# A gated two-layer attention block: the causal mask behind the second root, the last expert weighting behind the gates

## The chip, the cores and the metric

The kernel runs on the 8 cores of one Trainium2 chip. Each core computes one sequence of the batch, with no exchange between cores. The metric is the device time in microseconds of the slowest core of an execution; several executions are made, and a profile comes from one more. Five engines work beside one another on each core: TensorE (PE in the rows), VectorE (DVE), ScalarE (ACT), GpSimd (POOL) and SyncE (SP, which issues the loads and stores here).

## The reference

`x` is 8 sequences of 256 tokens with 128 features, `ctx` has the same shape. What is computed for one sequence:

```
x = x + tanh(g_xattn[0]) * attn0(layernorm(x), ctx, ctx)     # 16 heads, causal, no projections
x = x + tanh(g_ffn[0])   * linear_fp8(layernorm(x))          # activations rounded to fp8 by row
x = x + tanh(g_xattn[1]) * attn1(layernorm(x), ctx, wq, wk, wv, wo, rel_bias)
x = x + tanh(g_ffn[1])   * moe(layernorm(x))

def moe(x):                                  # 8 experts, the best 2 kept
    logits = x @ wg
    gates = softmax(where(top2(logits), logits, -inf))
    ev = silu(x @ w1[e]) * (x @ w3[e])       # for each expert e
    return sum_e gates[e] * ev[e]
```

## The kernel before, in words

A core splits its 256 tokens into two chunks of 128, numbered 0 and 1, and keeps everything in on-chip memory. The work is cut into small items, such as `M.0.1.3` (a maximum in layer 0, chunk 1, unit 3), and one table, TOKENS, lists all of them in one order. Each engine walks the table and takes the items that are its own: a table HOME gives the engine of each kind, and a suffix such as `@dve` moves one item to another engine. So an engine's queue is the table restricted to its items. An item waits with semaphores for the items that it reads (`done(...)` gives the semaphore and the count). There is no planner: what stands earlier in the table is issued earlier on its engine, and an engine never passes a waiting instruction.

The items that matter here:

- `q0stat.0.c` are the statistics of the first layer norm of chunk c (three steps), and `pow.0.c` takes one over the root of its variance on GpSimd (tile `rs`, the second input is `minus_half`). `q0d.c` subtracts the mean on VectorE (tile `d`).
- `k0hi`, `k0rest`, `k0mid`, `k0low` split the keys into bf16 parts; `qhi`, `qrest`, `qmid`, `qlow` do so for the queries. `qrest` writes `rq`, `k0rest` writes `rk`, `k0hi` and `k0mid` write `kx`, the others `qx` and `kx`.
- `kT` and `qT` turn these on TensorE (written to PSUM), `kc` and `qc` copy them out (tiles `kS` and `qA`). `qT.0.0.1+5` has 5 blank matmuls ahead of it (L973), which only keep TensorE busy; 8 more stand at the program's start (L1191).
- `caus` makes the causal mask on GpSimd (tile `causal`, an affine select over 128x512 bf16). The first pass of layer 0, `F.0.c.u` on TensorE, begins with a matmul that reads `causal` (L1015 for chunk 0), so it waits for `caus`. `M.0.c.u` takes the row maxima on VectorE.
- At the end, for each chunk c and each half t of four experts: `h1` and `h3` are the expert matmuls, `th` is a tanh on ScalarE, `si` and `ev` make the experts' values on VectorE (`si` reads `th` and PSUM, `ev` reads `sil` and PSUM; both appear as `probs` or `ev` in the rows).
- `lgs`, `rank`, `ge`, `gk` make the gates: `ge` is the exponential on ScalarE, `gk` the kept gate on VectorE. `gsum.c.0`, `.1`, `.2` sum the gates, take the reciprocal and scale it (tile `sc`); `rs3.c.0`, `.1`, `.2` are three tiny GpSimd steps that lead to `rsq`, which `gsum.c.2` reads.
- The two chunks are summed over experts in different ways. Chunk 0 weights the values by the gates (`gm.0.0` on ScalarE, `gm.0.1` on GpSimd, L656), then folds them in halves: `s1.0` 512 wide, `s2.0` 256 wide, `s3.0` 128 wide. Chunk 1 puts the gates on diagonals (`dg.1.0`, `dg.1.1`: eight ScalarE copies, tile `diag`) and lets TensorE do both weighting and sum (`acc.1.0`, `acc.1.1`, L1184).
- `y.c` on VectorE adds the scaled sum to the residual, and SyncE stores each chunk of `y` as soon as it is there.

The mask and the weighting have these lines:

```
elif kind == "caus":
    pool.wait_ge(sems["filled"], TOTAL["filled"])
    signal(pool.affine_select(out=causal[:, :, :], in_=causal[:, :, :], ...
```

Of the kernel before, what the change touches and what calls it, by code (L numbers as in the profile page):

```python
# [48 lines left out]
qhi.0.0@act qrest.0.0 q0stat.1.2@pool kT.0.0.1+2 qdup.0.0 k0hi.1 k0dup.1 qmid.0.0 q0d.1 kT.0.0.0 qlow.0.0 kc.0.0.1.1  # L49
k0rest.1 caus kc.0.0.0.0 rmax pow.0.1 qT.0.0.1+5 tabT qT.0.0.0 kc.0.0.1.0@dve qc.0.0.1 k1p F.0.0.2 kc.0.0.0.1@dve  # L50
qhi.0.1 k0mid.1 k0low.1 qrest.0.1 qc.0.0.0@act M.0.0.2 fv qdup.0.1 tabtr tab kT.0.1.1 kc.0.1.1.0@dve qmid.0.1@act
# [28 lines left out]
gsum.0.1 ev.0.1 gm.0.0@act rs3.0.1 h1.1.1 rs3.0.2 pow.3.1 th.1.0 rs3.1.0 lgs.1.0 lgs.1.1 nmr.1 ge.1 rank.1.0 rank.1.1  # L80
rank.1.2 rank.1.3 gsum.0.2 th.1.1 rs3.1.1 gk.1 dg.1.0 dg.1.1 h3.1.0 si.1.0 ev.1.0 si.1.1 h3.1.1 ev.1.1 gm.0.1 s1.0
s2.0@dve gsum.1.0 rs3.1.2 s3.0@dve gsum.1.1 gsum.1.2 acc.1.0 acc.1.1 y.0 y.1
""".split()
# [97 lines left out]
def gated_two_layer_kernel(nc, x, ctx_n, ctx_t, g_x, g_f, w8, w8s, b8, wq, wk, wv, wo, rel, wg, w1, w3,  # L181
# [7 lines left out]
    with ExitStack() as ctx:  # L189
# [51 lines left out]
        ev = sb("ev", [P, NT, 2, 4 * D])  # L241
# [9 lines left out]
        def done(kind, *at_):  # L251

            return sems[counter(kind, *at_)], STEPS.get(kind, 1) * PLACE[(kind, *at_)]
# [251 lines left out]
        def _(pool):  # L505
# [47 lines left out]
            for item in ORDER:  # L553
# [5 lines left out]
                elif kind == "pow":  # L559
                    i, c = at_  # L560
                    pool.wait_ge(*done(("q0stat", "x1s", "x2s", "x3s")[i], c, 2))
                    r = rs[i] if i < 3 else rh
                    signal(pool.tensor_tensor(r[:, c:c + 1], r[:, c:c + 1], minus_half[:, 0:1], ALU.pow), *item)  # L563
# [87 lines left out]
                elif kind == "gm":  # L651
                    c, t = at_
                    pool.wait_ge(*done("gk", c))
                    pool.wait_ge(*done("ev", c, t))
                    part, gate = by_expert(c, t)
                    pool.tensor_tensor(part, part, gate, ALU.mult).then_inc(sems[counter(*item)], STEPS["gm"])  # L656
# [16 lines left out]
        def _(dve):  # L673
# [144 lines left out]
            def gates(kind, c, step=0):  # L818
# [30 lines left out]
                elif kind == "gsum" and step == 1:  # L849
                    dve.wait_ge(*done("gsum", c, 0))  # L850
                    signal(v.reciprocal(gr[:, one], gs[:, one]), kind, c, step)
                elif kind == "gsum":
                    dve.wait_ge(*done("gsum", c, 1))
                    dve.wait_ge(*done("rs3", c, 2))
                    signal(v.tensor_tensor(sc[:, one], gr[:, one], rsq[:, one], ALU.mult), kind, c, step)

# [416 lines left out]
```

## Time and profile before

| what | value |
|---|---|
| executions timed | 68.33, 68.48 and 80.36 us, median 68.48 us |
| the profiled execution's own time | 68.23 us |
| span of its slowest core, first to last instruction | 66.5 us (all cores 66.3 to 66.5 us) |
| mean granted TensorE clock | 0.995 to 1.000 of full speed |
| busy share: PE, DVE, ACT, POOL | 87%, 83%, 73%, 60% |

The span is what the trace shows; the time has 1.73 us more around it (68.23 - 66.5). The kernel's two ends are where the shares say least: they average a middle in which TensorE and VectorE are both nearly full with two ends in which single short operations wait for one another. Two of the three timed executions are 0.2% apart.

### The profile page before, as it was taken

The page shows a single profiled execution, that of the slowest core. Times are in us where ns is not written, and L with a number is a line of the kernel's source. Part 1 is how long each engine was busy: PE and PEld are TensorE (multiplying, and loading weights), DVE is VectorE, ACT ScalarE, POOL GpSimd, SP SyncE. Part 2 cuts the span into 40 slices and gives each one's busy share as a digit, 9 for nine tenths or more (in the row PEclk, how much of TensorE's full clock was granted, in tenths as well). Part 3 has the DMA queues.
Part 4 walks back from the last instruction along what each step waited for, and adds up shares of the span by engine and source line. Part 5 has one row for each costly group of instructions (what it writes and reads, how often), then busy time and mean ns, then how long its engine had stood idle before and what let it go on. Part 6 is the DMA issues. An engine that isn't in the chain of part 4 may idle for free.

```text
span 66.5 us, 2020 instructions; the slowest of 8 cores (66.3 to 66.5 us)
## 1 busy us (share of the span) xinstructions
PE 57.9 (87%) x647; PEld 38.8 (58%) x648; DVE 55.2 (83%) x169; ACT 48.8 (73%) x115; POOL 39.9 (60%) x82
## 2 busy tenths in 40 slices
PE   1997688999999998997798799999999999995850
PEld 0335666785764664795467586676683558540740
DVE  4858999999998977488999999787868688999960
ACT  0857999996797995989959999765957715698600
POOL 6976518259869638144608649999977503499000
PEclk9999999999999999999999999999999999999998
DMA  0878316999930104999899986000000000000002
GB/s 0 135 175 153 62 22 57 205 218 224 266 83 14 30 0 38 142 161 293 133 198 277 156 283 235 0 0 0 10 0 0 0 0 0 10 0 5 0 0 79
DMA packets 8442, 6.09 MB, mean 92 GB/s; under 512 B 1216, under 2 KB 8384, under 8 KB 8432
## 3 DMA queue, kind: packets, MB, share of 16 engines
q1 hardware_dynamic: 8144, 5.83, 42.8%
q10 hardware_dynamic: 288, 0.13, 1.1%
q8 instruction: 6, 0.10, 0.6%
q14 instruction: 4, 0.03, 0.2%
HBM read 5.01 MB, written 0.16 MB: 78 GB/s over the span
## 4 chain that ended last, share of the span: by engine, by line
PE 54%; DVE 23%; ACT 7%; DMA 6%; issue 5%; POOL 1%; SPq 1%; DVEq 0%
PE pO L1070 9%; PE pE L1051 7%; DMA x_s<-x 6%; DVE qx L803 5%; PE pS L1028 3%; ACT probs L501 3%; PE pC L1169 3%; PE pC L1079 3%; PE pS L1018 3%; PE pS L1169 3%; PE pC L1038 3%; PE pS L1026 3%; PE pC L1175 3%; DVE probs L860 2%; PE pO L1184 2%
## 5 line engine op out<-in xcount | busy, mean ns | idle before, releaser
L803 DVE TENSOR_REDUCE qx<-pS 128x2 bf16<-128x512 f32 (+1 forms) x28 | 18.4, 688 | 1.0 <-PE pS L1028 0.6
L622 POOL TENSOR_TENSOR probs<-probs,ebias 128x512 f32<-128x512 f32 x11 | 13.7, 1275 | 1.4 <-ACT probs L501 1.4
L501 ACT ACTIVATE probs<-pE 128x512 f32<-128x512 f32 x23 | 13.3, 599 | 1.2 <-PE pE L1051 1.0
L1051 PE MATMUL pE<-qB,kS 128*128 128x128 bf16 x96 | 9.1, 220 | 0.0
L1070 PE MATMUL pO<-probs,vals 128*9 128x128 f32 x224 | 8.7, 274 | 0.2 <-POOL probs L616 0.2
L616 POOL TENSOR_SCALAR_AFFINE_SELECT probs<-probs 128x256 f32<-128x256 f32 (+1 forms) x12 | 5.8, 495 | 4.4 <-ACT probs L501 4.3
L1051 PEld LDWEIGHTS pE<-qB,kS 128*128 128x128 bf16 x96 | 6.3, 98 | 2.4 <-ACT probs L501 1.3
L1028 PE MATMUL pS<-kS,qA 128*128 128x256 bf16 x32 | 6.1, 272 | 1.1 <-DVE qx L803 0.8
L1070 PEld LDWEIGHTS pO<-probs,vals 128*9 128x9 f32 x224 | 4.8, 89 | 3.6 <-issue 2.3
L427 ACT ACTIVATE kS<-pC 64x512 bf16<-64x512 bf16 x10 | 5.9, 587 | 0.2
L563 POOL TENSOR_TENSOR rs<-rs,minus_half 128x1 f32<-128x1 f32 x6 | 3.4, 574 | 2.8 <-DVE rs L719 2.5
L427 ACT ACTIVATE o<-pO 128x256 f32<-128x256 f32 x7 | 2.7, 385 | 3.1 <-PE pO L1070 3.1
L1191 PE MATMUL pO<-blank 128*128 128x512 bf16 x8 | 3.5, 613 | 1.4 <-POOL blank L510 1.4
L1038 PE MATMUL pC<-idb,qx 128*128 128x128 bf16 x32 | 4.4, 219 | 0.0
L973 PE MATMUL pC<-blank 128*128 128x256 bf16 x26 | 4.2, 273 | 0.1
L427 ACT ACTIVATE qB<-pC 128x256 bf16<-128x256 bf16 x9 | 3.5, 386 | 0.4
L907 DVE TENSOR_TENSOR probs<-pE,ebias 128x512 f32<-128x512 f32 x5 | 3.3, 685 | 0.4 <-ACT pE L501 0.4
L501 ACT ACTIVATE pE<-pE 128x512 f32<-128x512 f32 x5 | 2.8, 586 | 0.8 <-PE pE L1051 0.8
L1028 PEld LDWEIGHTS pS<-kS,qA 128*128 128x128 bf16 x32 | 2.3, 97 | 1.9 <-DVE qx L803 1.6
L1079 PE MATMUL pC<-idf,o 128*128 128x128 f32 x16 | 3.4, 291 | 0.0
L427 ACT ACTIVATE qA<-pC 128x512 bf16<-128x512 bf16 x5 | 3.0, 595 | 0.4
L1184 PE MATMUL pO<-ev,diag 128*128 128x128 f32 x16 | 2.3, 284 | 1.0 <-DVE ev L865 1.0
(204 smaller groups left out, 145.6 us busy)
## 6 DMA issues: line engine op xcount, KB each, us to landing
ebias<-bias_by_distance SPq DMA_DIRECT2D x8, 384.0 KB, 11.5
w_s<-w SPq DMA_DIRECT2D x2, 512.0 KB, 7.7
kS<-blank SPq DMA_DIRECT2D x4, 128.0 KB, 4.8
kS<-blank SPq DMA_DIRECT2D x1, 256.0 KB, 4.5
ctxn<-ctx_n ACTq DMA_DIRECT2D x2, 64.0 KB, 3.2
x_s<-x SPq DMA_DIRECT2D x2, 64.0 KB, 3.0
ctxt<-ctx_t SPq DMA_DIRECT2D x1, 128.0 KB, 3.7
out<-y SPq DMA_DIRECT2D x2, 64.0 KB, 1.6
```

The source lines that it names most:

```text
L427: nc.scalar.activation(dst, src, ACT.Copy, scale=scale).then_inc(sems[counter(kind, *at_)], 1)
L501: nc.scalar.activation(dst, bank("G", *at_)[:, :], ACT.Exp, scale=1.0 if layer else SCALE).then_inc(sems[counter(*item)], 1)
L616: signal(pool.affine_select(out=pu, in_=pu, compare_op=ALU.is_ge, fill=0.0, base=0, pattern=[[0, HG if c == 0 else 2], [1, P]], channel_mu ...
L622: signal(pool.tensor_tensor(probs[1, c][:, u], probs[1, c][:, u], bias_of(c, u), ALU.mult), *item)
L803: signal(v.tensor_reduce(dst, bank("F", layer, c, u)[:, :].rearrange("p (n k) -> p n k", n=len(hs)), AX.X, ALU.max, negate=True), "M", lay ...
L973: mm(bank(*item)[:, 0:S], blank[:, 0:P], blank[:, 0:S], start=True, stop=True)
L1028: last = mm(dst[:, j * S:(j + 1) * S], q[:, u, :], k[:, h, :], start=True, stop=True)
L1038: last = tr(dst[:, a * P:(a + 1) * P], stack_of(qx[layer], c * H + HG * g + 2 * a), idb[:, :])
L1051: last = mm(dst[:, (2 * j + kb) * P:(2 * j + kb + 1) * P], k[:, h, tokens(kb)], q[:, u, :], start=True, stop=True)
L1070: last = mm(psum["O", 0][32 * j:32 * j + DH + 1, g * P:(g + 1) * P], vals[layer][:, kb, HG * g + j, :], src, start=(kb == 0), stop=(kb == ...
L1079: last = tr(dst[:, a * P:(a + 1) * P], o[layer][:, c, hf, a * P:(a + 1) * P], idf[:, :])
L1169: signal(mm(bank(*item)[:, :], x3T[:, tokens(c)], w1_s[:, 4 * t:4 * t + 4, :].rearrange("p e d -> p (e d)"), start=True, stop=True), *item)
```

## The change

The table of items is changed at two places, two waits are added on GpSimd, and one instruction of VectorE takes another form.

- At the start, `caus` moves behind `pow.0.1` in GpSimd's queue, and `pow.0.1` now also waits for `k0rest.1`, a VectorE item.
- At the end, `gm.0.1` also waits for `gk.1` (the gates of chunk 1), and `gm.0.1`, `s1.0`, `s2.0`, `s3.0` stand right behind it in the table. `s2.0` and `s3.0` move from VectorE to GpSimd. `rs3.1.2` stands ahead of them now, and `gsum.1.0` between the two pairs of `si` and `ev`.
- `gsum.c.2`, the product of two columns of 128x1, is written as a tensor-scalar instruction in place of a tensor-tensor one.

```diff
@@ TOKENS (start) @@
-k0rest.1 caus kc.0.0.0.0 rmax pow.0.1 qT.0.0.1+5 tabT qT.0.0.0 kc.0.0.1.0@dve qc.0.0.1 k1p F.0.0.2 kc.0.0.0.1@dve
+k0rest.1 kc.0.0.0.0 rmax pow.0.1 caus qT.0.0.1+5 tabT qT.0.0.0 kc.0.0.1.0@dve qc.0.0.1 k1p F.0.0.2 kc.0.0.0.1@dve
@@ TOKENS (end) @@
-rank.1.2 rank.1.3 gsum.0.2 th.1.1 rs3.1.1 gk.1 dg.1.0 dg.1.1 h3.1.0 si.1.0 ev.1.0 si.1.1 h3.1.1 ev.1.1 gm.0.1 s1.0
-s2.0@dve gsum.1.0 rs3.1.2 s3.0@dve gsum.1.1 gsum.1.2 acc.1.0 acc.1.1 y.0 y.1
+rank.1.2 rank.1.3 gsum.0.2 th.1.1 rs3.1.1 rs3.1.2 gk.1 gm.0.1 s1.0 s2.0 s3.0 dg.1.0 dg.1.1 h3.1.0 si.1.0 ev.1.0
+gsum.1.0 si.1.1 h3.1.1 ev.1.1 gsum.1.1 gsum.1.2 acc.1.0 acc.1.1 y.0 y.1
@@ gpsimd, pow @@
+                    if (i, c) == (0, 1):
+                        pool.wait_ge(*done("k0rest", 1))
@@ gpsimd, gm @@
+                    if (c, t) == (0, 1):
+                        pool.wait_ge(*done("gk", 1))
@@ vector, gsum step 2 @@
-                    signal(v.tensor_tensor(sc[:, one], gr[:, one], rsq[:, one], ALU.mult), kind, c, step)
+                    signal(v.tensor_scalar(sc[:, one], gr[:, one], rsq[:, one], None, ALU.mult), kind, c, step)
```

The lines of the kernel move by 2 to 4 (L544 stays, L563 becomes L565, L656 L660, L665 L669, L855 in the old numbering L859).

GpSimd's queue near the start, before: the two L563 rows are the roots of chunk 0 and chunk 1, L544 is the mask.

```order
L563 TENSOR_TENSOR rs0<-rs0,minus_half 128x1
L605 TENSOR_TENSOR kx0<-rk0,kx0 128x16x8
L568 TENSOR_SCALAR rs0<-mv0 128x1
L544 AFFINE_SELECT causal<-causal 128x512
L563 TENSOR_TENSOR rs0<-rs0,minus_half 128x1
L533 MEMSET vals0 128x32
```

GpSimd's queue at the same place in the changed kernel:

```order
L565 TENSOR_TENSOR rs0<-rs0,minus_half 128x1
L607 TENSOR_TENSOR kx0<-rk0,kx0 128x16x8
L570 TENSOR_SCALAR rs0<-mv0 128x1
L565 TENSOR_TENSOR rs0<-rs0,minus_half 128x1
L544 AFFINE_SELECT causal<-causal 128x512
L533 MEMSET vals0 128x32
```

The mask and the second root have changed places.

GpSimd's last instructions, before: L656 is the weighting, L665 the fold.

```order
L637 TENSOR_SCALAR rs3<-rh 128x1
L650 TENSOR_TENSOR nmr<-nm1,rs3 128x1
L641 TENSOR_SCALAR rsq<-rs3,half 128x1
L656 TENSOR_TENSOR ev<-ev,gk 128x512
L665 TENSOR_TENSOR ev<-ev 128x512
L644 TENSOR_TENSOR rsq<-rsq,rs3 128x1
```

GpSimd's last instructions in the changed kernel:

```order
L639 TENSOR_SCALAR rs3<-rh 128x1
L652 TENSOR_TENSOR nmr<-nm1,rs3 128x1
L643 TENSOR_SCALAR rsq<-rs3,half 128x1
L646 TENSOR_TENSOR rsq<-rsq,rs3 128x1
L660 TENSOR_TENSOR ev<-ev,gk 128x512
L669 TENSOR_TENSOR ev<-ev 128x512
L669 TENSOR_TENSOR ev<-ev 128x256
L669 TENSOR_TENSOR ev<-ev 128x128
```

Two folds are new on GpSimd, and the small step that leads to `rsq` stands ahead of the weighting.

VectorE's last instructions, before: the first L855 is `gsum.0.2`, L844 is `gk.1`, the L860 and L865 rows are the pairs of `si` and `ev` of chunk 1, the L927 rows the two folds, L959 the two results.

```order
L855 TENSOR_TENSOR sc<-gr,rsq 128x1
L844 SCALAR_TENSOR_TENSOR gk<-rank,ge 128x8
L860 SCALAR_TENSOR_TENSOR probs<-probs,pS 128x512
L865 TENSOR_TENSOR ev<-probs,pE 128x512
L860 SCALAR_TENSOR_TENSOR probs<-probs,pS 128x512
L865 TENSOR_TENSOR ev<-probs,pE 128x512
L927 TENSOR_TENSOR ev<-ev 128x256
L848 TENSOR_REDUCE gs<-gk 128x1
L927 TENSOR_TENSOR ev<-ev 128x128
L851 RECIPROCAL gr<-gs 128x1
L855 TENSOR_TENSOR sc<-gr,rsq 128x1
L959 SCALAR_TENSOR_TENSOR y<-ev,sc,x 128x128
```

VectorE's last instructions in the changed kernel:

```order
L859 TENSOR_SCALAR sc<-gr,rsq 128x1
L848 SCALAR_TENSOR_TENSOR gk<-rank,ge 128x8
L864 SCALAR_TENSOR_TENSOR probs<-probs,pS 128x512
L869 TENSOR_TENSOR ev<-probs,pE 128x512
L852 TENSOR_REDUCE gs<-gk 128x1
L864 SCALAR_TENSOR_TENSOR probs<-probs,pS 128x512
L869 TENSOR_TENSOR ev<-probs,pE 128x512
L855 RECIPROCAL gr<-gs 128x1
L859 TENSOR_SCALAR sc<-gr,rsq 128x1
L963 SCALAR_TENSOR_TENSOR y<-ev,sc,x 128x128
L963 SCALAR_TENSOR_TENSOR y<-pO,sc,x 128x128
```

The folds are gone from this queue, and the sum of the gates stands between the two pairs. ScalarE's and SyncE's queues are the same in both kernels, and TensorE's too.

## Rows read from the trace of the kernel before

**Rows 1.** The page, chain that ended last: share of the span by engine.

```profile
PE 54%; DVE 23%; ACT 7%; DMA 6%; issue 5%; POOL 1%; SPq 1%; DVEq 0%
```

**Rows 2.** Timeline, core 4, first 9.5 us: start, duration (us), engine, operation, count, idle before.

```profile
0.80 0.85 SPq L381 DMA_DIRECT2D x_s<-x  x2
3.88 0.28 DVE L901 TENSOR_SCALAR d<-x_s,mv 128x128 f32<-128x128 f32 x1
4.68 0.43 POOL L605 TENSOR_TENSOR kx<-rk,kx 128x128 bf16<-128x128 f32 x1
5.92 0.81 POOL L544 TENSOR_SCALAR_AFFINE_SELECT causal<-causal 128x512 bf16<-128x512 bf16 x1
6.14 0.67 DVE L901 TENSOR_SCALAR d<-x_s,mv 128x128 f32<-128x128 f32 x1
6.70 0.56 POOL L563 TENSOR_TENSOR rs<-rs,minus_half 128x1 f32<-128x1 f32 x1
6.95 0.28 DVE L691 TENSOR_TENSOR rk<-ctxn,kx 128x128 f32<-128x128 f32 x1
7.17 0.61 PE L999 MATMUL pS<-idb,qx 128*128 128x128 bf16 x8 [0.84 <-DVE qx L741]
8.12 0.38 PE L1015 MATMUL pS<-causal,idb 128*128 128x512 bf16 x1
```

**Rows 3.** Timeline, core 6, start and end: the same columns.

```profile
5.25 0.79 DVE L737 SCALAR_TENSOR_TENSOR rq<-d,rs,qx 128x128 f32<-128x128 f32 x1 [0.66 <-ACT qx L427]
5.25 0.64 POOL L544 TENSOR_SCALAR_AFFINE_SELECT causal<-causal 128x512 bf16<-128x512 bf16 x1
6.07 1.20 PE L973 MATMUL pS<-blank 128*128 128x256 bf16 x5
7.11 0.61 PE L999 MATMUL pS<-idb,qx 128*128 128x128 bf16 x8
8.06 0.38 PE L1015 MATMUL pS<-causal,idb 128*128 128x512 bf16 x1
...
64.15 0.35 DVE L959 SCALAR_TENSOR_TENSOR y<-pO,sc,x 128x128 f32<-128x128 f32 x1 [0.18 <-PE pO L1184]
```

**Rows 4.** Timeline, core 1, start and end: the first masked matmul and the last result.

```profile
7.86 0.38 PE L1015 MATMUL pS<-causal,idb 128*128 128x512 bf16 x1
...
63.91 0.35 DVE L959 SCALAR_TENSOR_TENSOR y<-pO,sc,x 128x128 f32<-128x128 f32 x1 [0.18 <-PE pO L1184]
```

**Rows 5.** Timeline, core 4, from 58.8 us to the last store's issue.

```profile
58.86 0.38 ACT L458 ACTIVATE ge<-lgs,nmr,rs 128x8 f32<-128x8 f32 x1
59.01 1.03 POOL L656 TENSOR_TENSOR ev<-ev,gk 128x512 f32<-128x512 f32 x1
59.05 1.01 DVE L855 TENSOR_TENSOR sc<-gr,rsq 128x1 f32<-128x1 f32 x1
59.99 0.15 DVE L844 SCALAR_TENSOR_TENSOR gk<-rank,ge 128x8 f32<-128x8 f32 x1
60.17 2.44 ACT L427 ACTIVATE diag<-idf,gk 128x128 f32<-128x128 f32 x8 [0.36 <-DVE gk L844]
60.19 1.27 POOL L665 TENSOR_TENSOR ev<-ev 128x512 f32<-128x512 f32 x1
62.09 0.69 DVE L865 TENSOR_TENSOR ev<-probs,pE 128x512 f32<-128x512 f32 x1
62.92 1.13 PE L1184 MATMUL pO<-ev,diag 128*128 128x128 f32 x8 [0.19 <-DVE ev L865]
63.55 0.16 DVE L855 TENSOR_TENSOR sc<-gr,rsq 128x1 f32<-128x1 f32 x1
63.67 0.35 DVE L959 SCALAR_TENSOR_TENSOR y<-ev,sc,x 128x128 f32<-128x128 f32 x1
64.20 0.35 DVE L959 SCALAR_TENSOR_TENSOR y<-pO,sc,x 128x128 f32<-128x128 f32 x1 [0.18 <-PE pO L1184]
64.58 0.35 SPq L381 DMA_DIRECT2D out<-y  x1
```

## The prediction

> **What bounds the kernel now.** I read the chain that ended last, for its shares; then the timelines of the two stretches that the change touches, on the slowest core and on others. The chain runs 54% through TensorE and 23% through VectorE, and 1% through GpSimd [rows 1]. So GpSimd's work matters only where it makes another engine late, and the reader should look for VectorE operations that last longer than their shape explains.
>
> There is one at each end. On core 4 the subtraction of the mean takes 0.28 us for chunk 0 and 0.67 us for chunk 1; the second one starts under the mask (GpSimd, 5.92 to 6.73 us) and ends at 6.81, right behind it [rows 2]. At the end, the product of two 128x1 columns takes 1.01 us at 59.05 and 0.16 us at 63.55; the long one starts under GpSimd's weighting (59.01 to 60.04) and ends with it [rows 5]. In both, VectorE is held until GpSimd's instruction is over. The Trainium skill (SBUF — State Buffer, Who interferes with whom) says that a VectorE instruction with two inputs in SBUF, or in a two-port mode, and a GpSimd one that reads SBUF exclude each other for a whole instruction; by that rule both rows are the same lock, and the trace agrees (1.01 against 0.16 us).
>
> What follows each hold is on the path. At the start TensorE idles 0.84 us for the last query piece, which stands behind the held operation in VectorE's queue [rows 2]. At the end `gk.1` stands behind the held product: its input `ge` was there at 59.24 (58.86 + 0.38), but it ran at 59.99, and ScalarE idled 0.36 us for it ahead of the diagonals [rows 5].
>
> A shift at the start reaches the end undiminished: the distance from the first masked matmul to the last result is 56.08 us on core 4 (64.20 - 8.12), 56.09 on core 6 and 56.05 on core 1, though the cores start 0.26 us apart [rows 2 to 5].
>
> **The end, step by step (times of core 4, before any shift from the start).** The weighting now waits for `gk.1`, so it no longer runs under the product. `gk.1` goes at about 59.28 in place of 59.99 (`ge` is done at 59.24): 0.71 us earlier. The diagonals had ScalarE free 0.36 us ahead of 60.17, so they start at 59.81 and the last ends at 62.25. The two pairs of `si` and `ev` follow `gk.1`, but the sum of the gates, about 0.1 us, stands between them, so the last `ev` comes about 0.6 us earlier, at 61.49, and ends at 62.18. Before, the last sum on TensorE started 0.14 us behind the end of that `ev` (62.09 + 0.69, then 62.92). Now the diagonals are the later input: I put the sum at 62.25 + 0.19 = 62.44, so 0.48 us earlier than 62.92, and the last result, if nothing else holds it, at 63.72.
>
> The result of chunk 0 stands ahead of it on VectorE and now waits for four GpSimd instructions in a row. Weighting from 59.50 (gk.1 ends at 59.43) for 1.03; between two dependent ones there is 0.15 us (59.01 + 1.03 = 60.04, then 60.19); the 512-wide fold 1.27, from 60.69 to 61.96 [rows 5]. The 256-wide and 128-wide folds have no row of their own. A two-input operation of 128 columns takes 0.43 us [rows 2], one of 512 takes 1.27 [rows 5]; on the line between them 256 columns take 0.71. The bounds are 0.43 and 1.27 for each; I take the line, since both its ends are the same kind of operation. With gaps of 0.12 the folds run from 62.08 to 62.79 and 62.91 to 63.34, and the result of chunk 0 starts at 63.40, 0.27 us earlier than 63.67. It ends at 63.75. The second result needs VectorE free at about 63.67 and TensorE at 63.72, so the GpSimd chain is hidden by 0.05 us and no more.
>
> The Trainium skill (GPSIMD Engine Reference, Elementwise — side-by-side cycle accounting) has a two-input addition 1.96 times slower on GpSimd than on VectorE and gives "use DVE for elementwise" as the rule, which speaks against moving the folds. By its ratio, applied to VectorE's times, the two folds would add some 0.2 us more to the chain and the last result would come near 63.9; the row of 0.43 us is at hand and the sum goes by it.
>
> The stores limit what is left. SyncE's two issues for the output start at 64.05 and 64.58 before. Two issues back to back take 0.85 us [rows 2]. With the first result at 63.75 the first issue starts at 63.78, so the second cannot end ahead of 64.63; before it ended at 64.93 [rows 5]. The end therefore gains 0.30 us, not 0.48.
>
> Two edits I cost at nothing. `rs3.1.2` ahead of the weighting: GpSimd waits there for `gk.1` anyway. `gsum` as a tensor-scalar: at its first place GpSimd is now idle. At the second it meets the folds. No row shows a 128x1 tensor-scalar under a GpSimd operation, so it may run in 0.16 us or be held like the product; held to the end of the last fold it would put 0.16 us between fold and result (63.56 in place of 63.40), and gain shrinks by that much. I take the short value, as its result is not due before 63.40, and keep 0.16 for the range.
>
> **The start.** The mask goes behind `pow.0.1`, which waits for `k0rest.1`, so VectorE loses its hold of 0.39 us on core 4 (0.67 - 0.28). Its queue behind it moves up by that: `k0rest.1` ends near 6.84 in place of 7.23. Then GpSimd: root from 6.92 for 0.56, mask from about 7.44. It takes 0.64 where nothing disturbs it [rows 3] and 0.81 at worst [rows 2], so it ends at 8.08 to 8.25. TensorE would read it at 8.14 to 8.31 against 8.12 now. So on this core the first masked matmul does not come earlier, though it could have come 0.39 earlier; the row maximum behind it, which waits on VectorE now, could gain about 0.2.
>
> Core 6, as long as core 4, looks different. Its held operation is another one (0.79 us under the mask), but its 5 blank matmuls run to 7.27 by their modelled ends and the query turn starts at 7.11 right behind them, with no wait for VectorE in the row [rows 3]. Freeing VectorE gives that core nothing, and its mask would be ready long before 8.06. As the time is the slowest core's, I take 0.05 us for the start: between a loss of 0.2 (core 4 with the slow mask, 8.31 against 8.12) and a gain of 0.39 (the whole hold), near the core where it is nothing.
>
> **Sum.** 0.30 + 0.05 = 0.35 us off the profiled execution's 68.23, so 67.88. The two timed executions that agree (68.33 and 68.48) lie 0.1 to 0.25 above the profiled one, so I forecast 68.0 us as the number to be measured, 0.7% under the median of 68.48.
>
> **Rivals.**
> Both ends pay in full: VectorE's hold at the start was what the slowest core waited for (0.39), and the end gives the 0.48 of TensorE's sum because the stores keep up. Then 0.87 off, 67.4 on the profile and 67.5 as measured. For it: the 0.84 us idle on core 4. Against it: core 6's row, and the issue pair of 0.85.
>
> The mask takes back what the end gives: it becomes the last input of the first masked matmul on the slowest core. With 8.31 against 8.12 the start loses 0.2, carried to the end, and about 0.1 remains: 68.1 to 68.4 as measured, no change. It decides when `k0rest.1` ends later than 6.8 us, so when the second half of `x` lands late, as on core 4.
>
> The fold chain becomes the end: GpSimd's short folds cost as much as the long one. Two folds of 1.27 put the first result at 63.40 + 0.56 + 0.84 = 64.80, the second behind it, and the last store's issue about 0.8 us later than now: 69.1 as measured, slower. It decides once the last fold ends later than about 63.85, 0.5 us behind my place for it. For it: GpSimd's spans are rough. Against it: the row of 0.43 for 128 columns.
>
> The change doesn't do what it says: the hold moves to another pair, such as the mask on the tensor-scalar `qhi.0.1` at 8.1. Then the start gives 0 and the end still 0.30; that is inside the forecast.
>
> **How the numbers follow.** The forecast (67.75 to 68.2) gets 0.57; both ends in full 0.15; the mask taking it back 0.18; the fold chain 0.06; 0.04 stays for what I don't see. The range runs from 67.4 to 68.5: it takes in all but the fold chain and the rest. A measurement of this kernel tells about 2% from no change, which is 1.37 us: under 67.1 counts as faster, over 69.85 as slower. No case with a chance of weight reaches either; I give 0.04 and 0.03 to what I don't see and the worst of the folds, and 0.93 to no change.
>
> **What the changed profile would show.** Right: the product at about 59 us takes 0.2 us or less on every core; `gk.1` ahead of 59.5; no VectorE operation over 0.5 us between 5 and 7 us; the mask at 7.1 to 7.5 us, 0.64 us long; folds of about 0.7 and 0.43; the two output issues back to back. Wrong: a wait of the L1015 matmul on GpSimd by more than 0.1 us on the slowest core; a wait of the first result on GpSimd of more than 0.5 us behind the end of `gsum.1.2` that also delays the second; or a distance from the first masked matmul to the last result that has not shrunk from 56.08 us by 0.3 or more.

## The result and the profile after

The changed kernel takes **68.13 us** (median of 20 executions, 67.98 to 68.56) against 68.38 us for the kernel before, measured beside it (20 executions): a ratio of **0.9969**, with a 95% interval of 0.9958 to 0.9981. That is 0.3%, or 0.25 us by the medians. The profiled execution took 68.11 us, before 68.23. One execution of the kernel before took 80.36 us and one of the last experiment 69.05, in a second, slower state of the chip, and the ratios leave such executions out.

The forecast of 68.0 us is 0.13 us away and the range of 67.4 to 68.5 holds the result; but of the 0.35 us in the sum 0.25 arrived by the medians and 0.12 between the two profiled executions, and below is where the rest stayed. Part of the nearness is luck: the forecast was 0.48 us under the median then at hand (68.48), and 0.10 of that was the kernel before itself, which comes to 68.38 over 20 executions.

The spans have come apart: cores 0, 2, 5 and 6 take 65.8 us, 1 and 4 take 66.0, but cores 3 and 7 take 66.4 and 66.3. Before, all eight lay at 66.3 to 66.5. The time is that of the slowest core, so six cores show what the change gives and two show what is counted.

First the chain that ended last, as the page has it by engine; this answers to [rows 1].

```profile
PE 67%; DVE 16%; POOL 5%; issue 5%; ACT 1%; POOLq 1%; DVEq 1%; ACTq 0%
```

GpSimd's share rose from 1% to 5%. It was not on the path, and now it is. The timeline of core 3, the slowest, shows the start (start, duration, engine, operation, idle before), answering to [rows 2].

```profile
5.25 0.35 DVE L741 SCALAR_TENSOR_TENSOR rq<-d,rs,qx 128x128 f32<-128x128 f32 x1 [0.66 <-ACT qx L427]
5.86 0.28 DVE L905 TENSOR_SCALAR d<-x_s,mv 128x128 f32<-128x128 f32 x1
6.08 1.27 PE L977 MATMUL pS<-blank 128*128 128x256 bf16 x5
6.70 0.56 POOL L565 TENSOR_TENSOR rs<-rs,minus_half 128x1 f32<-128x1 f32 x1 [1.39 <-DVE rk L695]
7.14 0.68 PE L1003 MATMUL pS<-idb,qx 128*128 128x128 bf16 x8
7.22 0.64 POOL L544 TENSOR_SCALAR_AFFINE_SELECT causal<-causal 128x512 bf16<-128x512 bf16 x1
7.64 0.42 DVE L878 COPY qA<-pS 128x512 bf16<-128x512 bf16 x1 [0.68 <-PE pS L1003]
8.16 0.38 PE L1019 MATMUL pS<-causal,idb 128*128 128x512 bf16 x1
8.96 0.35 DVE L741 SCALAR_TENSOR_TENSOR rq<-d,rs,qx 128x128 f32<-128x128 f32 x1
9.34 0.70 DVE L807 TENSOR_REDUCE qx<-pS 128x4 bf16<-128x512 f32 x1
```

Both operations that were held are short now: 0.35 us in place of 0.79 [rows 3] and 0.28 in place of 0.67 [rows 2]. But the five blank matmuls keep TensorE until 7.35, and the query turn comes behind them at 7.14 by the modelled starts, almost where it was (7.17 on core 4 and 7.11 on core 6). VectorE, set free, stands idle for 0.68 us in front of the copy of that turn. The same stretch on core 6, which took 65.8 us, answers to [rows 3].

```profile
5.62 0.71 PE L977 MATMUL pS<-blank 128*128 128x256 bf16 x5
6.48 0.61 PE L1003 MATMUL pS<-idb,qx 128*128 128x128 bf16 x8 [0.15 <-DVE qx L745]
7.21 0.64 POOL L544 TENSOR_SCALAR_AFFINE_SELECT causal<-causal 128x512 bf16<-128x512 bf16 x1
7.82 0.42 DVE L738 TENSOR_SCALAR qx<-d,rs 128x128 bf16<-128x128 f32 x1
8.11 0.38 PE L1019 MATMUL pS<-causal,idb 128*128 128x512 bf16 x1 [0.22 <-POOL causal L544]
8.74 0.70 DVE L807 TENSOR_REDUCE qx<-pS 128x4 bf16<-128x512 f32 x1
```

Here the same blanks take 0.71 us and start 0.46 us earlier, and the turn runs at 6.48. Now the mask is last at the first masked matmul: it ends at 7.85 and TensorE reads it at 8.11. That is no earlier than before (7.86 to 8.12), and still the core gains, as the last line shows. The first **row maximum** (L807) starts at 8.74; in the kernel before (L803) it started at 9.04 to 9.29, always 0.03 us behind VectorE's operation before it. So the masked matmul, which the prediction used as its mark, is the wrong one; the row maximum is the right one, as the table under the experiments shows.

The end of core 3, answering to [rows 5]:

```profile
59.06 0.20 DVE L859 TENSOR_SCALAR sc<-gr,rsq 128x1 f32<-128x1 f32 x1
59.29 0.17 DVE L848 SCALAR_TENSOR_TENSOR gk<-rank,ge 128x8 f32<-128x8 f32 x1
59.62 1.04 POOL L660 TENSOR_TENSOR ev<-ev,gk 128x512 f32<-128x512 f32 x1 [0.29 <-DVE gk L848]
59.73 2.45 ACT L427 ACTIVATE diag<-idf,gk 128x128 f32<-128x128 f32 x8
60.81 2.61 POOL L669 TENSOR_TENSOR ev<-ev 128x512 f32<-128x512 f32 x3
61.10 2.34 PE L1188 MATMUL pO<-ev,diag 128*128 128x128 f32 x16 [0.29 <-ACT diag L427]
62.27 0.21 DVE L859 TENSOR_SCALAR sc<-gr,rsq 128x1 f32<-128x1 f32 x1
63.56 0.35 DVE L963 SCALAR_TENSOR_TENSOR y<-ev,sc,x 128x128 f32<-128x128 f32 x1 [1.08 <-POOL ev L669]
63.83 0.35 DVE L963 SCALAR_TENSOR_TENSOR y<-pO,sc,x 128x128 f32<-128x128 f32 x1
63.95 0.82 SPq L381 DMA_DIRECT2D out<-y  x2
```

The product takes 0.20 us in place of 1.01, and `gk.1` runs at 59.29 in place of 59.99: 0.70 us earlier, as predicted. The last result starts 0.37 us earlier than 64.20. But the two issues of the stores end at 63.95 + 0.82 = 64.77, only 0.16 us ahead of 64.93. In front of the first result VectorE stands idle for 1.08 us, waiting for GpSimd's last fold. The chain of waits of the same core has each fold apart (start, duration, what).

```profile
60.81 1.28 POOL ev L669
...
62.16 0.73 POOL ev L669
...
62.93 0.50 POOLq L189
```

### The profile page after: what moved, and what is told of

Its sections match the earlier page's. It is cut to its first block, busy times and chain, and to the rows that moved or that the text cites. A ratio compares the mean times of both kernels' runs of the same rounds, so it can differ in the third digit from the quotient of the medians.

```text
span 66.4 us, 2023 instructions; the slowest of 8 cores (65.8 to 66.4 us)
## 1 busy us (share of the span) xinstructions
PE 59.2 (89%) x648; PEld 39.7 (60%) x648; DVE 53.6 (81%) x167; ACT 48.9 (74%) x115; POOL 41.0 (62%) x84
## 4 chain that ended last, share of the span: by engine, by line
PE 67%; DVE 16%; POOL 5%; issue 5%; ACT 1%; POOLq 1%; DVEq 1%; ACTq 0%
PE pO L1074 12%; PE pE L1055 8%; PE pO L1195 5%; DVE qx L807 5%; PE pC L1083 3%; PE pS L1032 3%; POOL ev L669 3%; PE pC L1173 3%; PE pC L1042 3%; PE pS L1022 3%; PE pS L1030 3%; PE pC L1179 3%; PE pS L977 2%; PE pC L1003 2%; POOL ev L660 2%
## 5 line engine op out<-in xcount | busy, mean ns | idle before, releaser
L807 DVE TENSOR_REDUCE qx<-pS 128x2 bf16<-128x512 f32 (+1 forms) x28 | 18.4, 688 | 1.0 <-PE pS L1032 0.6
L1032 PE MATMUL pS<-kS,qA 128*128 128x256 bf16 x32 | 6.1, 272 | 1.0 <-DVE qx L807 0.8
L565 POOL TENSOR_TENSOR rs<-rs,minus_half 128x1 f32<-128x1 f32 x6 | 3.5, 578 | 4.2 <-DVE rs L723 2.5
L1030 PE MATMUL pS<-kS,qA 128*128 128x256 bf16 x16 | 3.0, 271 | 0.0
```

Of the source, the lines that this page charges most:

```text
L807: signal(v.tensor_reduce(dst, bank("F", layer, c, u)[:, :].rearrange("p (n k) -> p n k", n=len(hs)), AX.X, ALU.max, negate=True), "M", lay ...
L1032: last = mm(dst[:, j * S:(j + 1) * S], q[:, u, :], k[:, h, :], start=True, stop=True)
```

## The experiments

All ratios are against the kernel before, run beside each kernel on the same chip; not all experiments ran on one chip, so they are held against each other by these ratios and by the distances in the table below. Both halves, the form of the product in either kernel and the run without the root's wait have 11 or 12 executions each, the others 5 or 6. Diffs are against the changed kernel unless the text says otherwise.

### Each end alone

The start alone: GpSimd's mask behind the root, and the end as it was.

```diff
-rank.1.2 rank.1.3 gsum.0.2 th.1.1 rs3.1.1 rs3.1.2 gk.1 gm.0.1 s1.0 s2.0 s3.0 dg.1.0 dg.1.1 h3.1.0 si.1.0 ev.1.0
-gsum.1.0 si.1.1 h3.1.1 ev.1.1 gsum.1.1 gsum.1.2 acc.1.0 acc.1.1 y.0 y.1
+rank.1.2 rank.1.3 gsum.0.2 th.1.1 rs3.1.1 gk.1 dg.1.0 dg.1.1 h3.1.0 si.1.0 ev.1.0 si.1.1 h3.1.1 ev.1.1 gm.0.1 s1.0
+s2.0@dve gsum.1.0 rs3.1.2 s3.0@dve gsum.1.1 gsum.1.2 acc.1.0 acc.1.1 y.0 y.1
-                    if (c, t) == (0, 1):
-                        pool.wait_ge(*done("gk", 1))
-                    signal(v.tensor_scalar(sc[:, one], gr[:, one], rsq[:, one], None, ALU.mult), kind, c, step)
+                    signal(v.tensor_tensor(sc[:, one], gr[:, one], rsq[:, one], ALU.mult), kind, c, step)
```

> Only the start of the change: mask behind the second root, and the root's wait for k0rest.1; the end as before. Theory A (the slowest core is set by the blank matmuls or by the mask, so the start pays almost nothing there): median ratio to the kernel before 0.998 to 1.001, the cores with early TensorE up to 0.3 us shorter, the slowest less than 0.1. Theory B (the start is where the measured 0.25 us come from): 0.996 to 0.997. The product at the end still takes about 1.0 us.

Measured: 68.26 us, ratio 0.9981 [0.9967, 0.9995]. Cores 66.0 to 66.6. Its slowest core is 2:

```profile
7.14 0.66 PE L1001 MATMUL pS<-idb,qx 128*128 128x128 bf16 x8
9.31 0.70 DVE L805 TENSOR_REDUCE qx<-pS 128x4 bf16<-128x512 f32 x1
...
62.73 0.42 DVE L929 TENSOR_TENSOR ev<-ev 128x256 f32<-128x256 f32 x1
63.18 0.29 DVE L929 TENSOR_TENSOR ev<-ev 128x128 f32<-128x128 f32 x1
```

The turn is behind the blanks (7.14), and the row maximum at 9.31 is 0.02 us later than on core 4 before. Cores 0 and 7 of the same execution, whose blanks took 0.71 us, have it at 8.74. So the start is worth 0.30 us or more on some cores and nothing on the slowest of this execution; over all executions it gives 0.11 us. The two folds on VectorE, 0.42 and 0.29 us, are the prices that GpSimd's are to be held against.

The end alone: the mask and the root in their old places.

```diff
-k0rest.1 kc.0.0.0.0 rmax pow.0.1 caus qT.0.0.1+5 tabT qT.0.0.0 kc.0.0.1.0@dve qc.0.0.1 k1p F.0.0.2 kc.0.0.0.1@dve
+k0rest.1 caus kc.0.0.0.0 rmax pow.0.1 qT.0.0.1+5 tabT qT.0.0.0 kc.0.0.1.0@dve qc.0.0.1 k1p F.0.0.2 kc.0.0.0.1@dve
-                    if (i, c) == (0, 1):
-                        pool.wait_ge(*done("k0rest", 1))
```

> Only the end of the change: weighting behind the gates, folds on GpSimd, product as tensor-scalar; the start as before. Theory A: most of the change's effect is here, ratio 0.997 to 0.998, last output issue 0.16 us earlier relative to the first masked matmul than before. Theory B: 0.999 to 1.001, since the GpSimd chain gives back what the gates gain.

Measured: 68.16 us, ratio 0.9973 [0.9957, 0.9989]; cores 66.1 to 66.3. The medians of the two parts are 0.11 and 0.21 us under the 68.37 of before; together 0.32 against the 0.25 of the whole, with intervals of some 0.1 us each, so no interaction is seen. The end is the larger part.

### What the table of marks says

This table shows where each gain arises. Its columns are read from the timelines of all eight cores: the start of the first row maximum on VectorE, and the distances from there to the start of the first result, to the start of the last result, and to the end of the second store's issue, which is the last thing that an engine does.

| kernel | row maximum, eight cores | to the first result | to the last result | to the end of the second issue |
|---|---|---|---|---|
| before | 9.04 to 9.29 | 54.34 to 54.41 | 54.87 to 54.94 | 55.61 to 55.67 |
| changed | 8.74 to 9.34 | 54.21 to 54.30 | 54.48 to 54.56 | 55.41 to 55.50 |
| start alone | 8.74 to 9.31 | 54.33 to 54.39 | 54.86 to 54.92 | 55.59 to 55.65 |
| end alone | 9.04 to 9.26 | 54.21 to 54.28 | 54.48 to 54.55 | 55.42 to 55.49 |
| the product's form alone | 9.04 to 9.38 | 54.27 to 54.32 | 54.79 to 54.84 | 55.52 to 55.57 |
| changed, with the old form | 8.74 to 9.36 | 54.26 to 54.28 | 54.53 to 54.55 | 55.46 to 55.48 |
| last fold on VectorE | 8.74 to 9.29 | 54.01 to 54.08 | 54.28 to 54.35 | 55.21 to 55.28 |
| folds on VectorE | 8.74 to 9.19 | 53.95 to 54.00 | 54.24 to 54.30 | 55.16 to 55.21 |
| folds on VectorE, no blanks | 8.74 to 8.77 | 53.93 to 53.99 | 54.23 to 54.29 | 55.13 to 55.20 |

The distances hold to within 0.09 us on all cores of a kernel and follow the end's version; the row maximum follows the start's. So the kernel's span is nearly a sum of the two, and each can be read by itself.

Which result times the second store is not the same in all of them. An issue starts 0.38 us behind the result that it stores, where nothing else holds it. Before, that is true of both: 63.67 to 64.05, and 64.20 to 64.58, so the second store is timed by the **last** result. In the changed kernel the last result at 63.83 would allow an issue at 64.21, but the second one starts at 64.34, right behind the first issue (63.95): it is timed by the **first** result. So the 0.39 us that the last result gained arrive only in part. By the last column the end gains about 0.19 us (0.21 from core 4 before to core 3 changed). The end alone measured 0.21.

### Who sets the end: the folds

Both short folds back on VectorE, behind the gates' product, and the rest as changed.

```diff
-rank.1.2 rank.1.3 gsum.0.2 th.1.1 rs3.1.1 rs3.1.2 gk.1 gm.0.1 s1.0 s2.0 s3.0 dg.1.0 dg.1.1 h3.1.0 si.1.0 ev.1.0
-gsum.1.0 si.1.1 h3.1.1 ev.1.1 gsum.1.1 gsum.1.2 acc.1.0 acc.1.1 y.0 y.1
+rank.1.2 rank.1.3 gsum.0.2 th.1.1 rs3.1.1 rs3.1.2 gk.1 gm.0.1 s1.0 dg.1.0 dg.1.1 h3.1.0 si.1.0 ev.1.0
+gsum.1.0 si.1.1 h3.1.1 ev.1.1 gsum.1.1 gsum.1.2 s2.0@dve s3.0@dve acc.1.0 acc.1.1 y.0 y.1
```

> The changed kernel with the 256-wide and the 128-wide fold back on VectorE, behind gsum.1.2. Theory A (the GpSimd fold chain sets the end now): the first result starts about 0.4 us earlier, the second is bound by TensorE's sum, 0.2 to 0.25 us earlier, the second output issue ends 0.3 to 0.45 us earlier; 0.995 of the changed kernel, 0.991 to 0.993 of the kernel before. Theory C (the stores or TensorE's sum set the end, the folds are hidden): equal to the changed kernel within 0.1 us.

Measured: **67.73 us**, ratio 0.9907 [0.9888, 0.9926]; cores 65.5 to 66.0. The end of its slowest core, 4:

```profile
60.99 2.34 PE L1188 MATMUL pO<-ev,diag 128*128 128x128 f32 x16 [0.28 <-ACT diag L427]
62.30 0.74 DVE L931 TENSOR_TENSOR ev<-ev 128x256 f32<-128x256 f32 x2
63.18 0.35 DVE L963 SCALAR_TENSOR_TENSOR y<-ev,sc,x 128x128 f32<-128x128 f32 x1
63.48 0.35 DVE L963 SCALAR_TENSOR_TENSOR y<-pO,sc,x 128x128 f32<-128x128 f32 x1
63.56 0.83 SPq L381 DMA_DIRECT2D out<-y  x2
```

VectorE is idle there anyway, and does both folds in 0.74 us, between 62.30 and 63.04. On GpSimd they run from 62.16 to 63.43 (core 3, above, whose row maximum lies 0.15 us later). The first result comes 0.27 us sooner after the row maximum (middles of the table's ranges), where 0.4 had been expected, and the wait of 1.08 us is gone. The time fell by 0.40 us by the medians. In the profiled execution what is beyond 0.27 lies at the start, which this edit does not touch: the latest core has its row maximum at 9.19 against 9.34. With 6 executions the interval alone is 0.13 us wide to either side.

Only the last fold on VectorE:

```diff
-...gk.1 gm.0.1 s1.0 s2.0 s3.0 dg.1.0 dg.1.1 ...
-... gsum.1.1 gsum.1.2 acc.1.0 acc.1.1 y.0 y.1
+...gk.1 gm.0.1 s1.0 s2.0 dg.1.0 dg.1.1 ...
+... gsum.1.1 gsum.1.2 s3.0@dve acc.1.0 acc.1.1 y.0 y.1
```

> The changed kernel with only the 128-wide fold back on VectorE. Theory A: it saves the difference of the two engines' times (0.46 - 0.29) and little of the hand-over, so 0.1 to 0.25 us against the changed kernel, less than both folds together; 0.994 to 0.996 of the kernel before. Theory C: no difference to the changed kernel.

Measured: 67.93 us, ratio 0.9923 [0.9901, 0.9945]; cores 65.6 to 66.2. On core 4 the first result starts at 63.35 with the row maximum at 9.29: a distance of 54.06, between 54.22 (63.56 - 9.34) and 53.99 (63.18 - 9.19). By the middles of the table's ranges the last fold gives back 0.20 us (0.1 to 0.25 had been expected) and the other 0.07; the ratio is lower than the 0.994 to 0.996 that was expected.

### What holds VectorE

Only the form of the small product, in the kernel before: tensor-scalar in place of tensor-tensor, everything else as it was.

```diff
-                    signal(v.tensor_tensor(sc[:, one], gr[:, one], rsq[:, one], ALU.mult), kind, c, step)
+                    signal(v.tensor_scalar(sc[:, one], gr[:, one], rsq[:, one], None, ALU.mult), kind, c, step)
```

> The kernel before with one edit: gsum step 2 as a tensor-scalar instruction. It runs under GpSimd's weighting at about 59 us as before. Theory L (VectorE is held only by an operation that takes two inputs from on-chip memory, and the product was the first such one): the product takes about 0.2 us in place of 1.01, but gk.1, which also has two such inputs, stands right behind it and is held in its place (about 0.9 us in place of 0.15); its end, and the time, stay as before, ratio 0.999 to 1.001. Rival (the form alone cures the hold): gk.1 ends near 59.45 and the end gains 0.3 to 0.5 us, ratio 0.993 to 0.996.

Measured: 68.23 us, ratio 0.9986 [0.997, 1.0001]: no difference that the interval confirms. Its slowest core, 1, at the gates:

```profile
59.06 1.03 POOL L656 TENSOR_TENSOR ev<-ev,gk 128x512 f32<-128x512 f32 x1
59.09 0.20 DVE L855 TENSOR_SCALAR sc<-gr,rsq 128x1 f32<-128x1 f32 x1
59.31 0.80 DVE L844 SCALAR_TENSOR_TENSOR gk<-rank,ge 128x8 f32<-128x8 f32 x1
```

The product is free (0.20 us under the weighting), and the hold has moved to the next instruction with two inputs in SBUF: `gk.1`, at the same width of 8 columns, takes 0.80 us here and 0.15 to 0.17 elsewhere, and ends with GpSimd's weighting. The hold does not depend on the instruction's size, and it is passed down the queue until GpSimd ends. Still the form alone is not worth nothing: `gk.1` ends at 60.11 (59.31 + 0.80), 0.02 us behind the weighting, where before it had to run behind the held product and ended at 60.14 on a core whose row maximum was 0.09 us earlier. The table has it on all cores: the distance to the end of the second issue falls by about 0.10 us, which the interval of the time can't tell from nothing, and which was not expected.

A tensor-scalar isn't free of the hold as such. Only the one of a single column is shown free; the subtraction of the mean, a tensor-scalar of 128 columns, was held to 0.67 us [rows 2]. On other cores of the kernel before the mask held an operation with one input: a cast took 0.67 us in place of 0.22 on core 0, another 0.77 in place of 0.28 on core 2.

The other way round: the changed kernel with the old form of the product.

```diff
-                    signal(v.tensor_scalar(sc[:, one], gr[:, one], rsq[:, one], None, ALU.mult), kind, c, step)
+                    signal(v.tensor_tensor(sc[:, one], gr[:, one], rsq[:, one], ALU.mult), kind, c, step)
```

> The changed kernel with the product of gsum step 2 as tensor-tensor again. Theory L (two inputs from on-chip memory are held by a GpSimd operation, one with a scalar column is not): the second product, at about 62.3 us under the folds, takes 0.4 to 1.2 us in place of 0.21, the first one is free; if it is held to the end of the last fold, the first result starts 0.1 to 0.2 us later, ratio 0.998 to 1.000 of the kernel before. Rival (the form has no part in it): 0.2 us for both products and the changed kernel's time.

Measured: 68.17 us, ratio 0.9962 [0.9936, 0.9988]: the same as the changed kernel. Core 5, second product:

```profile
60.74 2.62 POOL L669 TENSOR_TENSOR ev<-ev 128x512 f32<-128x512 f32 x3
62.20 0.64 DVE L859 TENSOR_TENSOR sc<-gr,rsq 128x1 f32<-128x1 f32 x1
63.51 0.35 DVE L963 SCALAR_TENSOR_TENSOR y<-ev,sc,x 128x128 f32<-128x128 f32 x1 [0.67 <-POOL ev L669]
```

Under the folds the tensor-tensor product is held to 0.64 us, where the tensor-scalar takes 0.21. It costs nothing, since the result waits for the last fold in both. By the table's last column this kernel gains 0.17 us at its end. The whole change gains 0.19 there and the form by itself 0.10. The two overlap, since both free `gk.1`, and the move of the weighting (with the folds) is the larger. The hold is real in either place, and only the one in front of `gk.1` was on the path.

### The start: blanks, mask and root

Folds on VectorE as above, and no blank matmuls in front of the query turn.

```diff
-k0rest.1 kc.0.0.0.0 rmax pow.0.1 caus qT.0.0.1+5 tabT qT.0.0.0 ...
+k0rest.1 kc.0.0.0.0 rmax pow.0.1 caus qT.0.0.1 tabT qT.0.0.0 ...
```

> Folds on VectorE as in e3, and the 5 blank matmuls ahead of the query turn left out. Theory A (on the slowest core TensorE still runs at its lower level and the blanks, which run to 7.2 us there, are what the query turn waits for): the slowest core's start moves to that of the others, 0.2 to 0.3 us less than e3, 0.987 of the kernel before. Rival (the blanks are what brings TensorE to its higher level; without them it stays low for longer): equal to e3 or slower by 0.2 to 1 us, with matmuls of 128 columns at twice their time beyond 7 us.

Measured: **67.50 us**, ratio **0.987** [0.9848, 0.9891], the best of all runs; in the profiled execution every core is at 65.5 or 65.6, in the other four the slowest is at 65.6 to 66.0. Core 1:

```profile
5.22 1.06 PE L993 MATMUL pE<-idb,kx 128*128 128x128 bf16 x8
6.47 0.61 PE L1003 MATMUL pS<-idb,qx 128*128 128x128 bf16 x8 [0.19 <-DVE qx L745]
7.21 0.64 POOL L544 TENSOR_SCALAR_AFFINE_SELECT causal<-causal 128x512 bf16<-128x512 bf16 x1
8.10 0.38 PE L1019 MATMUL pS<-causal,idb 128*128 128x512 bf16 x1 [0.48 <-POOL causal L544]
8.74 0.70 DVE L807 TENSOR_REDUCE qx<-pS 128x4 bf16<-128x512 f32 x1
```

The eight key matmuls at 5.22 take 1.06 us here, as on core 3 of the changed kernel; on its core 6 they take 0.61. With no blanks behind them the query turn starts at 6.47 all the same, on all cores the mask is last, and the row maximum is at 8.74 to 8.77. So what separated cores 3 and 7 was the blanks: five of them, started at 6.08 and 1.27 us long, end at 7.35. The other reading, that the blanks bring TensorE to its full pace and work behind them would be slow without them, did not come true: the slow pace is over by 6.9 us on every core, and the masked matmul takes 0.38 us as ever. The executions lie at 67.28 to 67.68 us, those with five blanks at 67.60 to 67.90; the two intervals overlap at the edge, so it is the row maximum on the eight cores that shows the cause.

Two blanks in place of five, to see whether some are wanted:

```diff
-k0rest.1 kc.0.0.0.0 rmax pow.0.1 caus qT.0.0.1+5 tabT qT.0.0.0 ...
+k0rest.1 kc.0.0.0.0 rmax pow.0.1 caus qT.0.0.1+2 tabT qT.0.0.0 ...
```

> As e6, with 2 blank matmuls in place of 5. Theory A: three blanks less at 0.21 us each at the lower level bring the slowest core's query turn to the place of the others, 0.1 to 0.3 us less than e3. Rival: no gain over e3, as the level rises later by what was saved.

Measured: 67.66 us, ratio 0.991 [0.9883, 0.9937]; cores 65.5 to 65.9. It overlaps both neighbours (0.9907 with five, 0.987 with none), no core is later than 9.06 at the row maximum, and the gain over five blanks is 0.07 us by the medians, where 0.1 to 0.3 was expected and nothing is confirmed. No run shows a use for the blanks at this place.

The changed kernel, five blanks and all, without the root's wait for `k0rest.1`, so that root and mask may go early:

```diff
-                    if (i, c) == (0, 1):
-                        pool.wait_ge(*done("k0rest", 1))
```

> The changed kernel without the wait of pow.0.1 for k0rest.1: the root runs at once and the mask right behind it, at about 5.8 to 6.5 us, under VectorE's query and key operations. Theory A (the wait buys VectorE's freedom, which only the cores with early TensorE can use, and costs the mask's lateness): a VectorE operation is held again by up to 0.5 us, the first masked matmul no longer waits for the mask, and the time is within 0.1 us of the changed kernel. Rival (the wait is what makes the start pay): 0.1 to 0.3 us slower than the changed kernel.

Measured: 68.13 us, ratio 0.997 [0.9956, 0.9984]: the changed kernel's time. The mask now ends at 7.09 on core 0 and the masked matmul there starts at 7.48. But the slowest core, 4, has five blanks of 1.27 us, turn at 7.14 and row maximum at 9.39, with no wait for the mask. An earlier mask does not help a core that the blanks hold. On core 6, where the mask starts at 5.98, VectorE's query piece under it takes 0.73 us in place of 0.28: the hold is back.

Last, both: folds on VectorE, no blanks, no wait.

> Folds on VectorE, no blank matmuls ahead of the query turn, and no wait of pow.0.1 for k0rest.1. Theory A (in e6 all cores stand at 8.11 us for the mask, so the mask's lateness is the last limit of the start): the first masked matmul starts at 7.5 to 7.7 us, the key turn behind it at 8.4 to 8.6 in place of 8.76, 0.15 to 0.35 us less than e6, ratio 0.982 to 0.985. Rival (the hold on VectorE comes back with the early mask and costs as much): equal to e6, 0.986 to 0.988.

Measured: 67.83 us, ratio 0.99 [0.9871, 0.9928]. The gain that was expected (0.982 to 0.985) did not come, and the rival (the hold comes back and costs as much) was right in kind: the kernel is slower rather than faster than with the wait (0.987; the intervals overlap, but the profiled cores lie at 65.7 to 66.1 us against 65.5 to 65.6). Its slowest core, 5:

```profile
5.98 0.65 POOL L544 TENSOR_SCALAR_AFFINE_SELECT causal<-causal 128x512 bf16<-128x512 bf16 x1
6.05 0.73 DVE L743 TENSOR_TENSOR qx<-rq,qx 128x128 bf16<-128x128 f32 x1
6.92 0.61 PE L1001 MATMUL pS<-idb,qx 128*128 128x128 bf16 x8 [0.86 <-DVE qx L743]
8.13 0.68 PE L1086 MATMUL pO<-wk_s,ctxt 128*128 128x128 f32 x4 [0.60 <-DMA wk_s<-wk]
9.29 0.70 DVE L805 TENSOR_REDUCE qx<-pS 128x4 bf16<-128x512 f32 x1 [0.28 <-PE pS L1026]
```

Root and mask go early, the mask runs over VectorE's sum of the query piece (two inputs in SBUF), and that is held to 0.73 us in place of 0.28: the hold is back, one instruction further on, and TensorE waits 0.86 us for it. The same is seen on cores 0, 2 and 7. On core 5 TensorE also waits for the load of `wk`, which no edit here touches. Cores 4 and 6 have no hold and wait for the same load, 0.71 and 0.48 us: with the mask early, `wk` is the next input to come late, and their row maxima at 8.95 and 8.73 are no better than 8.74. So by the profiles the wait that the change adds is worth having, but only once the blanks no longer cover it.

## Why the prediction was right, and where it was off

**What bounds the kernel: right.** Both long operations were holds by GpSimd. The Trainium skill (SBUF — State Buffer, Who interferes with whom) says that an instruction of VectorE with two inputs in SBUF, or in a two-port mode, and a GpSimd instruction that reads SBUF keep each other out for a whole instruction. The runs agree in four places: 0.80 us for `gk.1` under the weighting, 0.64 for the old product under the folds, 0.73 for the query piece under the early mask, and 0.20 to 0.21 for a tensor-scalar of one column that is not held.

**`gk.1`, the diagonals, TensorE's sum: right in their order and up to 0.13 us too late, but no longer deciding.** `gk.1` at 59.28 was predicted, 59.29 found; the diagonals at 59.81, found 59.73; the second half of TensorE's sum at 62.44, found 62.31. TensorE's last sum ended by 63.44 (61.10 + 2.34) and would have allowed the last result at about 63.6, ahead of my 63.72.

**The fold chain "is hidden by 0.05 us and no more": this step failed.** The folds themselves were well sized: 1.28, 0.73 and about 0.46 us (62.97 to 63.43) against 1.27, 0.71 and 0.43. The hand-overs at the chain's two ends were not. From the end of `gk.1` (59.46) to the weighting (59.62) passed 0.16 us where I had put 0.07, and from the last fold's end (63.43) to the result (63.56) 0.13 where I had put 0.06. The two gaps between the folds were shorter than I had them (0.07 and 0.08 in place of 0.12 each), which takes 0.09 back, and the four durations and the end of `gk.1` add 0.01 to 0.03 each. So the first result came at 63.56 in place of 63.40; with the row maximum 0.05 us later on this core, 0.11 of it belongs to the chain. I had called such a wait a sign of being wrong once it is over 0.5 us and also delays the second result, and it does both: 1.08 us, and the second result stands 0.27 us behind the first, at 63.83, where TensorE would have allowed 63.6. The step was also inconsistent with my own sum: there the first result times both stores, so the chain set the time already in the forecast, and "hidden" was true of the last result at most. What it costs is shown by the folds on VectorE: 0.27 us.

**The stores: right.** The issues, 0.53 us apart before and timed each by its own result, stand back to back now, 0.82 us where I had 0.85, and the end gains what they allow. With the row maximum 0.05 us later on core 3, the second issue ended 0.16 us earlier, so the end's term is 0.21 us in place of 0.30: the chain's 0.11 off it and 0.03 back from the shorter issues, to within 0.01.

**The price of the product's form: right.** 0.20 and 0.21 us. The other case, a product held to the end of the last fold and 0.16 us between that and the result, did not arise even with the old form: it is held to 0.64 us, is over at 62.84 with the 256-wide fold, and the result waits for the last fold all the same.

**The start: small as forecast, half right in the reason.** I took a gain of 0.05 us, from a core where the mask comes last and one where the blanks do. In this profile the slowest core is a blank-bound one and lost 0.05 us at the row maximum (9.34 against 9.29, slowest core against slowest). Core by core the change gave 0.03 to 0.53 us on six cores and took 0.21 and 0.04 on cores 3 and 7. Over all executions the start alone gives 0.11 us by the medians. That the term came out so near is in part luck, as the slow cores are others in each execution.

The mask's place and length were right (7.22, 0.64 us), but it takes 0.26 us from its end to TensorE and not 0.06. That made it the last input at the masked matmul on most cores. It cost little: VectorE waits 0.12 us in front of the row maximum on those cores in place of 0.03, and the row maximum started 0.30 us sooner than on the best core before. My mark was misplaced. The distance from the first masked matmul to the last result fell to 55.67 us on core 3 and 55.12 on core 6, which would have passed for a gain of 0.41 to 0.96 us at the end, where the row maximum shows 0.39. My third sign of being wrong (a distance that has not shrunk by 0.3) therefore stayed away without telling anything.

**The rivals.** Both ends in full: not so, although the six early cores are near it (spans of 65.8 to 66.0), and the kernel with the folds on VectorE and no blanks gets there (65.5). The mask takes it back: not so; it is last on most cores, where it costs some 0.09 us, and not on the slowest. The fold chain becomes the end: its mechanism is what happened, at 0.11 us over my own times for the chain instead of a whole microsecond, because the short folds were short. I had given the mechanism only the extreme price. The hold that moves to another pair: in full only in three of the experiments (`gk.1`, and twice the query piece). In the changed kernel the tensor-scalar that I had named, `qhi.0.1`, takes 0.42 us in place of 0.29 on cores 0, 1, 2, 5 and 6, where it starts just ahead of the mask's end (7.82 and 7.85 on core 6), and what stands behind it moves by 0.06 us. No run separates the mask from the small fills of GpSimd behind it.

**The Trainium skill's ratio of 1.96** (GPSIMD Engine Reference, Elementwise — side-by-side cycle accounting) would have put the last result near 63.9; it started at 63.83. The ratio itself isn't what the rows show: 0.73 to 0.42 for 256 columns and 0.46 to 0.29 for 128, so 1.7 and 1.6. Its rule to leave elementwise work to VectorE was right here: the folds there bring 68.13 down to 67.73 us.

## What to carry to other kernels

An operation of VectorE that is longer than its shape explains and ends with a GpSimd instruction was held by it in every case here. Freeing the held operation passes the hold to the next one in the queue, and gains only what that one no longer runs behind it (0.10 us here); moving GpSimd's instruction to where VectorE waits anyway removes it. Before moving work to GpSimd in exchange, count its hand-overs in as well as its instructions, and ask which engine is idle in front of the result. Where two stores go out one behind the other, ask which of the two results times the second: it changed here, and half of what the last result gained was lost by it.

On several cores, look for the mark from which the distance to the end is the same on every core, and split the gain there. A gain on six of eight cores is none until the two others are found out, here by filler matmuls that nobody needed.

## What the runs showed of the hardware that I had not expected

- Hand-overs from and to GpSimd are longer than 0.06 us: 0.16 from VectorE into GpSimd (59.46 to 59.62), 0.13 from GpSimd into VectorE (63.43 to 63.56), and 0.26 from the mask into TensorE (7.85 to 8.11). Between two dependent GpSimd instructions it is 0.07 to 0.15 (62.09 to 62.16, and 60.67 to 60.81).
- The same matmuls at the start run at two paces on different cores of one execution. Core 3 and then core 6 (duration of one in ns as least, median, most; first and last start):

```profile
L977 PE MATMUL pS<-blank x5: 421/421/421, 6.1 to 6.9; 128*128 128x256 bf16 x5
L977 PE MATMUL pS<-blank x5: 272/272/273, 5.6 to 6.1; 128*128 128x256 bf16 x5
```

  From 1.27 us for five and 0.42 for one, the blanks of core 3 start 0.21 us apart, and those of core 6 0.11 us apart (0.71 and 0.27). That is 1.2 and 2.3 columns a ns, the paces of the two levels of 1.2 and 2.4 GHz, though the granted clock is recorded as 1.00 on both. The stretch from 6 to 7 us on core 3 (stretch; busy PE, PEld, DVE, ACT, POOL with counts; granted clock, DMA share, GB/s):

```profile
6.00:7.00 1.00, 1.00 (x8) 0.75 (x7) 0.96 (x5) 0.95 (x3) 0.30 (x1) 1.00 1.08 118
```

  So the clock's record does not show this step, and the distance between starts does. By that distance the fast pace begins between about 4.5 us (core 5) and 7.3 us (core 3) in the changed kernel, last on cores 3 and 7, whose spans are the longest. TensorE was busy with the same blanks on all of them before. What decides on which core it comes late isn't settled; it changes from one execution to the next. A core that is late here stays late: core 3 has its row maximum 0.60 us behind core 0 and its last result 0.56.
- GpSimd's two-input additions do not get shorter in step with their width: 1.27 us for 512 columns, 0.73 for 256 and 0.46 for 128, a quarter of the columns for more than a third of the time.
